# A causal maximum taken straight from PSUM by one VectorE instruction per map, with the attention loops written out

**Profile.** How to read it: one execution, slowest core, us unless ns; L and a number is a source line. 1 busy time by engine, 2 the same in 40 slices (tenths; PEclk the granted TensorE clock), 3 DMA queues, 4 the chain that set the end, 5 groups by cost and what they waited for, 6 DMA issues and landing times.

```text
span 721.8 us, 15620 instructions
## 1 busy us (share of the span) xinstructions
PE 643.6 (89%) x4540; PEld 310.8 (43%) x4540; DVE 511.4 (71%) x1179; ACT 484.9 (67%) x1092; POOL 235.2 (33%) x367
## 2 busy tenths in 40 slices
PE   6098929999989999899998999999997889999996
PEld 2054303344433443333433334433333345547995
DVE  7069727778777787778777787787875843577887
ACT  4354827888878888788887888888886555753000
POOL 4463213435243352434525254352541310000000
PEclk9679969999999999999999999999999979999999
DMA  5244710110101101011010101101000000000000
GB/s 177 93 162 153 195 65 25 45 50 23 67 27 42 43 26 67 20 49 38 31 65 15 55 25 42 54 17 67 2 2 1 1 0 1 0 2 1 16 15 30
DMA packets 17832, 32.66 MB, mean 45 GB/s; under 512 B 3153, under 2 KB 14033, under 8 KB 15441
## 3 DMA queue, kind: packets, MB, share of 16 engines
q1 hardware_dynamic: 16768, 31.52, 12.2%
q10 hardware_dynamic: 1008, 0.52, 0.2%
HBM read 24.17 MB, written 7.34 MB: 44 GB/s over the span
## 4 chain that ended last, share of the span: by engine, by line
PE 67%; DVE 9%; ACT 8%; issue 7%; DMA 5%; POOL 2%; SPq 1%; ACTq 0%; DVEq 0%; POOLq 0%
PE bank L1150 19%; PE bank L1213 16%; PE bank L1098 11%; PE bank L1269 8%; PE bank L1254 8%; DVE m_raw L795 7%; DMA arena<-arena 4%; ACT arena L708 3%; ACT rest L698 2%; ACT arena L683 2%; PE bank L1080 1%; ACT arena L678 1%; PE bank L1176 1%; POOL o_all L547 1%; POOL arena L542 1%
## 5 line engine op out<-in xcount | busy, mean ns | idle before, releaser
L795 DVE TENSOR_REDUCE m_raw<-bank 128x1 f32<-128x512 f32 (+3 forms) x492 | 290.4, 649 | 129.5 <-PE bank L1098 103.6
L708 ACT ACTIVATE arena<-bank 128x512 f32<-128x512 f32 (+3 forms) x768 | 327.7, 509 | 70.9 <-PE bank L1213 68.9
L1098 PE MATMUL bank<-arena 128*128 128x128 bf16 (+3 forms) x1152 | 193.8, 276 | 43.7 <-DMA arena<-arena 33.7
L1213 PE MATMUL bank<-arena 128*128 128x512 bf16 (+3 forms) x768 | 218.1, 333 | 11.2 <-ACT rest L698 6.2
L599 POOL TENSOR_SCALAR_AFFINE_SELECT arena<-arena 128x512 f32<-128x512 f32 x128 | 84.1, 657 | 271.7 <-ACT arena L708 190.7
L1150 PE MATMUL bank<-arena 128*32 128x512 f32 (+3 forms) x1536 | 165.1, 504 | 0.8 <-POOL arena L599 0.8
L1098 PEld LDWEIGHTS bank<-arena 128*128 128x128 bf16 x1152 | 90.4, 98 | 125.8 <-DVE m_raw L795 43.0
L1213 PEld LDWEIGHTS bank<-arena 128*128 128x128 bf16 x768 | 66.1, 97 | 171.1 <-ACT arena L708 110.5
L698 ACT ACTIVATE rest<-bank 128x512 f32<-128x512 f32 x116 | 70.6, 609 | 29.1 <-issue 21.8
L594 POOL TENSOR_SCALAR_AFFINE_SELECT rest<-rest 128x512 f32<-128x512 f32 x116 | 73.6, 634 | 37.5 <-ACT rest L698 35.3
L795 DVE TENSOR_REDUCE m_raw<-rest 128x4 f32<-128x512 f32 x116 | 78.8, 679 | 0.1
(11 more groups left out here) (137 smaller groups left out, 387.2 us busy)
## 6 DMA issues: line engine op xcount, KB each, us to landing
arena<-parts SPq DMA_DIRECT2D x96, 192.0 KB
parts<-arena SPq DMA_DIRECT2D x16, 384.0 KB, 4.7
w<-in_W SPq DMA_DIRECT2D x1, 1024.0 KB, 5.8
out<-o_all SPq DMA_DIRECT2D x4, 256.0 KB, 2.3
xT<-in_XT SPq DMA_DIRECT2D x2, 256.0 KB, 4.4
xT<-in_XT SPq DMA_DIRECT2D x1, 512.0 KB, 5.8
arena<-mT SPq DMA_DIRECT2D x32, 8.0 KB, 1.8
arena<-arena SPq DMA_DIRECT2D x16, 16.0 KB
```

Of the source, the lines that this page charges most:

```text
L708: nc.scalar.activation(probs[slot][:, c, a - P * s:z - P * s], ring_b[idx % NRING][:, 0:z - a], ACT.Exp, scale=SCALE).then_inc(s_bfree, 1)
L795: return nc.vector.tensor_reduce(out=m_raw[:, c0:c1, i, n], in_=src[:, 0:(c1 - c0) * w].rearrange("p (c k) -> p c k", k=w), axis=AX.X, op= ...
L1098: last = nc.tensor.matmul(dst[:, at:at + z - a], q_op[buf][:, c, i * P:(i + 1) * P], k_op[buf][:, c, a:z], start=True, stop=not masked)
L1213: nc.tensor.matmul(ring_b[b_idx % NRING][:, 0:hi - lo], k_op[u % NBUF][:, c, s * P:(s + 1) * P], q_op[u % NBUF][:, c, lo:hi], start=True, ...
```

**Old kernel.**

- time, median of 3 runs: 725.45 us (725.11 to 726.63)
- span of the profiled execution: 721.8 us
- TensorE matmul busy: 643.6 us (89%)
- VectorE busy: 511.4 us (71%)
- ScalarE busy: 484.9 us (67%)
- GpSimd busy: 235.2 us (33%)
- the 16 groups: about 106 us to 560 us of the span

**Task.**

```python
A1 = jnp.where(causal, jnp.einsum('bhnd,bhmd->bhnm', Q1, K1) * scaling, -jnp.inf)
A2 = jnp.where(causal, jnp.einsum('bhnd,bhmd->bhnm', Q2, K2) * scaling, -jnp.inf)
attn = jax.nn.softmax(A1, axis=-1) - lam * jax.nn.softmax(A2, axis=-1)
O = jnp.einsum('bhnm,bhmd->bhnd', attn, V)
...
x = _layernorm(x + Oc @ Wo.T)
# then gelu(x @ W1[e]) @ W2[e] for the expert e of each token, times its gate, and a second layernorm
```

**Change tried.** The max pass treats the diagonal square as the last columns of its tile. A unit that holds a diagonal is no longer sent to the other ring: VectorE reads each of its maps from PSUM, adds a causal mask of the same width from SBUF (zeros, and -1e30 above the diagonal) and takes the maximum, in one instruction per map. ScalarE's copies, GpSimd's masks and VectorE's reductions of the diagonal squares are gone, and so are TensorE's mask matmuls in the units ahead of the loop. A group had 38 units with 38 VectorE instructions (30 on PSUM, 8 on SBUF). It now has 38 units on PSUM in which VectorE runs 16 plain reductions of one 512-column map and 32 masked ones, 8 each of 128, 256, 384 and 512 columns. TensorE's matmuls for the max pass go from 72 to 48 per group over the same columns. The four engines' loops over groups 1 to 12, and SyncE's, are written out.

```diff
-        for n, (a, z) in enumerate(spans(0, P * i)):
+        for n, (a, z) in enumerate(spans(0, P * (i + 1))):
             maps = max(1, 1 << (BANK // (z - a)).bit_length() - 1)
...
-def diagonal_unit(i):
-
-    return (i, 2, 0, MAPS, P * i, P * (i + 1))
+def holds_diagonal(unit):
+
+    return unit[-1] > P * unit[0]
...
-    items = [("diagonal", step)] if has_diagonal(step, n) else []
-    items += [("score", (step, c, a, z)) for c in range(MAPS) for a, z in spans(P * step, N)]
+    items = [("score", (step, c, a, z)) for c in range(MAPS) for a, z in spans(P * step, N)]
...
-                        if kind == "diagonal":
-                            act.wait_ge(s_bfill, nb + (idx + 1))
-                            if n or s >= NDIAG:
-                                act.wait_ge(s_dused, n8 + (u * NT + s - NDIAG + 1))
-                            nc.scalar.activation(rest[:, (u * NT + s) % NDIAG, :], ring_b[idx % NRING][:, :], ACT.Copy).then_inc(s_bfree, 1)
-                            continue
...
-                    if has_diagonal(s, n):
-
-                        waited(s_bfree, nb + (NRING + first + b_before(n, s) - b_before(n) + 1))
-                        diagonal = rest[:, (u * NT + s) % NDIAG, :].rearrange("p (c k) -> p c k", c=MAPS)
-                        nc.gpsimd.affine_select(out=diagonal, in_=diagonal, compare_op=ALU.is_ge, fill=-1.0e30, base=0,
-                                                pattern=[[0, MAPS], [-1, P]], channel_multiplier=1).then_inc(s_dmask, 1)
...
-            with act.Fori(0, LOOPS) as it:
-                for u in range(1, UNROLL + 1):
-                    body(it, u, u)
-            for n in range(1 + LOOPS * UNROLL, G):
+            for n in range(1, G):
                 body((n - 1) // UNROLL, (n - 1) % UNROLL + 1, n)
...
-            def take_max(unit, src):
+            def take_max(unit, slot):
 
                 i, n, c0, c1, a, z = unit
-                w = z - a
+                w, src = z - a, ring_a[slot]
+                if holds_diagonal(unit):
+                    for c in range(c0, c1):
+                        here = slice((c - c0) * w, (c - c0 + 1) * w)
+                        last = nc.vector.tensor_tensor_reduce(out=summed[:, slot, here], in0=src[:, here],
+                                                              in1=causal[:, BANK - w:BANK], scale=1.0, scalar=-3.0e38,
+                                                              op0=ALU.add, op1=ALU.max, accum_out=m_raw[:, c, i, n:n + 1])
+                    return last
                 return nc.vector.tensor_reduce(out=m_raw[:, c0:c1, i, n], in_=src[:, 0:(c1 - c0) * w].rearrange("p (c k) -> p c k", k=w),
                                                axis=AX.X, op=ALU.max)
...
-                    if masked:
-                        last = nc.tensor.matmul(dst[:, at:at + P], identb[:, :], causalb[:, :], start=False, stop=True)
```

More of the change, by code:

```diff
@@ L34 @@
 UNROLL = NBUF
-LOOPS = (G - 3) // UNROLL
 MAX_FIRST, MAX_EARLY = [7, 6, 4, 5], [0, 3, 1, 2]
-DIAGONALS = MAX_FIRST + MAX_EARLY
-NDIAG = 4
-INVERT_AFTER = 2
+INVERT_AFTER = 10
 SHIFT_LAG = 3
 COPY_STEP = 0
-LATENCY, MASK_TIME, DIAG_TIME = 450, 5500, 5500
+LATENCY, MASK_TIME = 450, 5500
 MAX_COST, EXP_COST, PRODUCT_COST = (2.5, 250), (2, 120), 4.7
@@ L90, in max_units @@
     return out
-def diagonal_unit(i):
-    return (i, 2, 0, MAPS, P * i, P * (i + 1))
-def has_diagonal(d, n):
-    return n + (1 if d < len(MAX_FIRST) else 2) < G
+def holds_diagonal(unit):
+    return unit[-1] > P * unit[0]
 def a_items(n):
@@ L170, in columns @@
     def columns(kind, what):
-        if kind in ("shift", "out", "diagonal"):
+        if kind in ("shift", "out"):
             return BANK
@@ L181, in pe_order @@
     work = sum(pe_cost(*x) for x in scores + maxima) + sum(PRODUCT_COST * (z - a) for _, (a, z) in products)
-    pace = PACE * work / max(1, sum(reader_cost(*x, *MAX_COST) for x in maxima + [x for x in scores if x[0] == "diagonal"]))
+    pace = PACE * work / max(1, sum(reader_cost(*x, *MAX_COST) for x in maxima))
     order, vector, now, due = [], [], 0, 0
@@ L219, in pe_order @@
             order.append(("b", *x))
[L220 to L223, removed]
+            if x[0] == "score" and (not scores or scores[0][0] != "score" or scores[0][1][0] > x[1][0]):
                 masked[x[1][0]] = b_done[-1] + MASK_TIME
@@ L229, in pe_order @@
             drained = now if t == -1 else drained
[L231 to L235, removed]
+    vector = [x[1:] for x in vector]
     return order, vector
@@ L240 @@
 N_A = len(a_items(0))
-FIRST_UNITS = [diagonal_unit(i) for i in MAX_FIRST + MAX_EARLY] + max_units(MAX_FIRST + MAX_EARLY)
-EARLY_UNITS = [diagonal_unit(i) for i in MAX_EARLY] + max_units(MAX_EARLY)
+FIRST_UNITS = max_units(MAX_FIRST + MAX_EARLY)
+EARLY_UNITS = max_units(MAX_EARLY)
 FIRST_A = len(FIRST_UNITS) + 1 + len(EARLY_UNITS)
-assert UNROLL * N_A % NRING == 0 and UNROLL * N_B % NRING == 0 and UNROLL * NT % NDIAG == 0 and UNROLL * NT % NSLOT == 0
+assert UNROLL * N_A % NRING == 0 and UNROLL * N_B % NRING == 0 and UNROLL * NT % NSLOT == 0
 def build(nc, X, XT, WqT, WkT, WvT, WoT, lq1, lk1, lq2, lk2, rms, Wg, W1, W2, c_ident, c_causal, c_same, c_before,
@@ L269, in build @@
         identb = sb("identb", [P, P], BF16)
-        causalf = sb("causalf", [P, P])
-        causalb = sb("causalb", [P, P], BF16)
+        causal = sb("causal", [P, BANK])
         same = sb("same", [P, P])
@@ L292, in build @@
         late_at, v_at = 6 * 2 * T, 7 * 2 * T
-        rest = sb("rest", [P, NDIAG, BANK])
+        rest = sb("rest", [P, 2, BANK])
+        summed = rest[:, :, :].rearrange("p r n -> p (r n)").bitcast(BF16).rearrange("p (r n) -> p r n", n=BANK)
         v_all = arena[:, v_at:v_at + G * 2 * NT * 2 * DH].rearrange("p (g h t d) -> p g h t d", g=G, h=2, t=NT)
@@ L310, in build @@
         o_two = sb("o_two", [P, NT, 2, 2 * DH])
-        m_raw = sb("m_raw", [P, MAPS, NT, 3])
+        m_raw = sb("m_raw", [P, MAPS, NT, 2])
         m_neg = sb("m_neg", [P, MAPS * NT])
@@ L380, in build @@
         s_afill = sem("s_afill")
-        s_dmask = sem("s_dmask")
-        s_dused = sem("s_dused")
         s_afree = sem("s_afree")
@@ L513, in _ @@
             body(0, 0, 0)
-            with sp.Fori(0, LOOPS) as it:
-                for u in range(1, UNROLL + 1):
-                    body(it, u, u)
-            for n in range(1 + LOOPS * UNROLL, G):
+            for n in range(1, G):
                 body((n - 1) // UNROLL, (n - 1) % UNROLL + 1, n)
@@ L626, in _ @@
             nc.scalar.dma_start(ident[:, :], c_ident).then_inc(s_masks, 16)
-            nc.scalar.dma_start(causalf[:, :], c_causal).then_inc(s_masks, 16)
+            nc.scalar.dma_start(causal[:, BANK - P:BANK], c_causal).then_inc(s_masks, 16)
             for m, v in enumerate((lq1, lk1, lq2, lk2)):
@@ L758, in _ @@
             nc.vector.memset(nlam[:, 0:1, :], 1.0)
+            nc.vector.memset(causal[:, 0:BANK - P], 0.0)
             nc.vector.memset(m_parts[:, :, :], 0.0)
@@ L776, in _ @@
             dve.wait_ge(s_masks, 16 * 2)
-            nc.vector.tensor_copy(identb[:, :], ident[:, :])
-            nc.vector.tensor_copy(causalb[:, :], causalf[:, :]).then_inc(s_const, 1)
+            nc.vector.tensor_copy(identb[:, :], ident[:, :]).then_inc(s_const, 1)
             dve.wait_ge(s_lam, 16 * 4)
@@ L789, in _, with split_max @@
             dve.wait_ge(s_const, 7)
-            def take_max(unit, src):
+            def take_max(unit, slot):
                 i, n, c0, c1, a, z = unit
-                w = z - a
+                w, src = z - a, ring_a[slot]
[6 more added lines that the diff above has]
+                    return last
                 return nc.vector.tensor_reduce(out=m_raw[:, c0:c1, i, n], in_=src[:, 0:(c1 - c0) * w].rearrange("p (c k) -> p c k", k=w),
                                                axis=AX.X, op=ALU.max)
-            def split_max(a_done, chain, d_done=None):
+            def split_max(a_done, chain):
                 dve.wait_ge(s_afree, a_done)
-                if d_done is not None:
-                    dve.wait_ge(s_dused, d_done)
                 nc.vector.tensor_reduce(out=m_neg[:, :], in_=m_raw[:, :, :, :].rearrange("p c t n -> p (c t) n"),
@@ L824, in _ @@
                 dve.wait_ge(s_afill, idx + 1)
-                take_max(unit, ring_a[idx % NRING]).then_inc(s_afree, 1)
+                take_max(unit, idx % NRING).then_inc(s_afree, 1)
                 idx += 1
@@ L833, in _ @@
                 dve.wait_ge(s_afill, idx + 1)
-                take_max(unit, ring_a[idx % NRING]).then_inc(s_afree, 1)
+                take_max(unit, idx % NRING).then_inc(s_afree, 1)
                 idx += 1
             def body(it, u, n):
-                na, n8 = it * (UNROLL * N_A), it * (UNROLL * NT)
+                na = it * (UNROLL * N_A)
                 a = a_before(n) - (n - u) * N_A
@@ L843, in body @@
                 for k, (kind, what) in enumerate(items):
```

(19 more changed lines are left out.)

**Estimate beforehand.** TensorE was put at about 71% of the steady chain of waits, with VectorE just under the period. Loops -8 us, steady groups -4 and +3 ahead of the loop gave -9 us: 716 us, between 698 and 743 us.

**After the run.** New time over old: 1.045, so slower.

The changed kernel takes 757.1 us (754.39 to 761.99), the kernel before 725.28 us: a ratio of 1.045, with a 95% interval of 1.0417 to 1.0488. It is 32 us slower. The profiled execution of the changed kernel is the slowest of its four runs (762.0 us), with a span of 760.2 us, so the two profiles lie 38.4 us apart, more than the medians.

A forecast was written before the change was run, and what follows sets the result against it.

The forecast's parts named there:

- 4 us for the steady groups: Steady stretch: a period of about 29.9 us becomes about 0.3 us shorter, saving 4 us over 14 groups.
- only if VectorE keeps up: Condition on the ScalarE and TensorE savings: VectorE's 26.4 to 29.2 us a group must stay under the period.
- The gaps of the hardware loop: Ends of loop rounds: writing loops out removes three 2.2 to 2.4 us standstills and a little more, about 8 us.
- ScalarE relieved of 0.61 us eight times a group: ScalarE in each group: eight copies go, 4.9 us, and TensorE's score ring no longer waits behind them.
- 24 short matmuls fewer a group, perhaps 1 us: TensorE in each group: 24 short matmuls go, perhaps 1 us, helping only if VectorE keeps up.
- VectorE as the danger, 26.4 to 29.2 us a group: VectorE in each group: 32 masked reductions raise its work from about 25 us to just under the period.
- 3 us lost ahead of the loop: Ahead of the loop, where VectorE does a whole group's maxima: 3 us lost.
- The strongest way to the other side: VectorE, accumulator read per masked instruction, no overlap: 31.7 us sets the period, near 748 us; slower overall had chance 0.34.

**Why the prediction was wrong.**

The forecast was 716 us, 9 us less than before: 8 us for the loops, 4 us for the steady groups, and 3 us lost ahead of them. Measured were 757.1 us, 32 us more.

The main cause of the measured 32 us is the order in which the changed program lays down the work, not the work itself. Two engines that run their lists in order were made to wait. VectorE's reciprocal of the softmax sums came after the 11th item of its list in each group, and VectorE stood idle 3.75 us there until ScalarE had made the copy that it reads. TensorE's list ended each group with a row of max units (pieces of the first pass over the scores) that only VectorE could drain. Moving the reciprocal five items later took the kernel from 757.1 to 736.1 us; setting the constant that paces TensorE's max units from 1.2 to 1.1 alone took it to 726.9 us; both together to 716.8 us. The two together are worth 40.3 us, and 40.6 us separate the changed kernel from the one before with its loops written out (716.5 us).

**The step that failed.** The forecast said that the relief helps "only if VectorE keeps up", compared VectorE's load with the period, found it just under, and made the period 0.3 us shorter. It put the waits that the new lists bring at nothing, without a reason; it never asked when VectorE would reach each item. The period became 2.8 us longer, 32.7 us, with VectorE at 73%. Both faults stand in the diff, in lines that the excerpt above does not show:

```diff
-INVERT_AFTER = 2
+INVERT_AFTER = 10
...
-    pace = PACE * work / max(1, sum(reader_cost(*x, *MAX_COST) for x in maxima + [x for x in scores if x[0] == "diagonal"]))
+    pace = PACE * work / max(1, sum(reader_cost(*x, *MAX_COST) for x in maxima))
```

The first constant had named the third diagonal, which was the 21st item of VectorE's list; it now names the 11th item. The second line belongs to the order builder, from which the diagonals' share of time has been taken out. In the list that the changed builder makes for a steady group, the second transposed output stands behind 13 max units, and the reciprocal that needs it behind 11; the last six max units stand behind all the scores. Laying the new lists beside the old ones, where the reciprocal stands behind 21 items and no max unit behind the scores, shows both before anything runs.

The other terms of the forecast, one by one:

- **The gaps of the hardware loop.** The forecast took off 8 us for three standstills of 2.2 to 2.4 us and a little at the ends. Writing out the loops of the kernel before, and nothing else, took it from 725.0 to 716.5 us, 8.5 us. This term was right in size, though not all engines stand still: in the gap at 299.9 us ScalarE is idle 2.61 us with nothing to wait for and TensorE 2.17 us waiting for ScalarE, while VectorE works until 302.58 us. The Trainium skill, in "Runtime: NRT & Kernel Launch", section "Instruction fetch mechanics", says that a taken branch to a target outside the pages at hand makes the engine fetch it before it can go on; ScalarE's idle time at the end of each round agrees, and the profile of the kernel before has one packet of an instruction queue (q14) within each of the three gaps (208.45 to 210.9, 299.9 to 302.5 and 391.5 to 393.8 us). That ScalarE waits for that packet is not shown.
- **ScalarE relieved of 0.61 us eight times a group.** The copies did go: with the reciprocal later and the pace at 1.1, ScalarE is busy 250.9 of 350 us in the steady stretch, where the kernel before with its loops written out has it busy 302.0 us. But those two kernels take 716.8 and 716.5 us. TensorE is busy 339.5 and 341.2 of the 350 us in them, 97%, so the copies were hardly the limit. The forecast was right to ask for more than the removed work before it counted a gain, and still counted 4 us for the steady groups that were not there.
- **24 short matmuls fewer a group, perhaps 1 us.** It cannot be seen on its own. What the runs show is that all the removals together bought nothing measurable with the two constants mended (716.8 against 716.5 us).
- **VectorE as the danger, 26.4 to 29.2 us a group.** The forecast took VectorE's work a group from about 25 us to this. The term was too large and aimed at the wrong limit. VectorE works 24.4 us a group after the change and 25.5 us with the two constants mended, against 23.6 us before. The masked instruction is listed at 285, 420, 551 and 687 ns for its four widths, plus 83 ns for the accumulator read, but a row of them starts every 0.21, 0.345, 0.48 and 0.61 us, because each starts while the records of the one before still run. Priced by that pitch, the 32 of them take 8 x (0.21 + 0.345 + 0.48 + 0.61) = 13.2 us, where the forecast had 16.6 to 19.2 us and took off 2.5 us for overlap over all instructions. With the masked form replaced by plain reductions the kernel still took 746.9 us, and with it kept and the two constants mended 716.8 us.
- **3 us lost ahead of the loop.** Not seen: the wait for the shifted operands that starts the groups ends at 106.1 us after and 105.7 us before.
- **The strongest way to the other side.** The forecast's rival gave 748 us, near the measured 757.1 us, but by a mechanism that the runs do not bear out: an accumulator read on each masked instruction and no overlap, with VectorE full at 31.7 us. The reads are there, 512 of them at 83 ns; the overlap is there too, and VectorE was idle for 27% of the steady stretch. That its number was near is chance. The accumulator read as an instruction of its own is as the Trainium skill has it in "VectorE: DVE Perf Modes", section "Two Vector instructions with no wait between them".

What stays open: why the loss from the pace and the loss from the reciprocal overlap as they do (21.0 and 30.2 us alone, 40.3 us together) was not taken apart further. That the builder lets max units trail because scores seem cheaper to it once ScalarE's copies are out is read from its code, and no run isolates it. Nor does a run break up the last row of max units alone: the pace constant moves other units as well. No other values of the two constants were run, so 716.8 us need not be the best that the change can do.

The granted clock explains little of the loss. It was 0.952 of full speed on average in the profiled execution of the changed kernel, which took 762.0 us; its two runs at 0.962 and 0.963 took 756.4 and 754.4 us, still 31 and 29 us more than the kernel before. In the profiled execution two groups in a row, with a mean granted clock of 0.95 from 341.16 to 373.89 us, took 34.3 us each in place of 32.7 us:

```profile
341.16 0.22 DVE L779 COPY mT<-bank 64x128 bf16<-64x128 bf16 x1 [0.35 <-PE bank L1064]
...
375.44 0.22 DVE L779 COPY mT<-bank 64x128 bf16<-64x128 bf16 x1 [0.34 <-PE bank L1064]
...
409.71 0.22 DVE L779 COPY mT<-bank 64x128 bf16<-64x128 bf16 x1 [0.35 <-PE bank L1064]
```

**What to carry to other kernels.**

When a change takes items out of one engine's list, every place that counts items in it, and every cost model that orders it, has moved as well: find each wait in the new lists and ask what its producer's list puts in front of it. An engine at 73% that others wait for, as VectorE here, points to its order before its load; here its longest idle time stood in front of the instruction to move. Before calling an idea slow, give it its own order: the same change was 32 us slower or, by two constants, 8.2 us faster than the kernel before, though the 8.2 us are no more than what the written-out loops bring alone (8.5 us).

**What the runs showed of the hardware that was not expected.**

The masked VectorE instruction and its accumulator read follow each other sooner than their listed times say. At 128 columns it is listed at 285 ns and its read at 83 ns, and three in a row started 0.21 us apart. These are lines of the timeline after:

```profile
298.99 0.28 DVE L758 CUSTOM_DVE_ANT_0 rest<-bank,causal 128x128 bf16<-128x128 f32 x1
...
299.19 0.08 DVE L758 DVE_READ_ACCUMULATOR2_ANT m_raw<- 128x1 f32 x1
299.19 0.28 DVE L758 CUSTOM_DVE_ANT_0 rest<-bank,causal 128x128 bf16<-128x128 f32 x1
...
299.40 0.08 DVE L758 DVE_READ_ACCUMULATOR2_ANT m_raw<- 128x1 f32 x1
299.40 0.29 DVE L758 CUSTOM_DVE_ANT_0 rest<-bank,causal 128x128 bf16<-128x128 f32 x1
```

The read and the next masked instruction bear the same start. Four masked maps of 128 columns thus took 0.84 us by start times, one plain reduction of the same 512 columns about 0.62 us; at 512 columns the two forms hardly differ (0.61 us masked, 0.62 us plain, from start to start).
